# Turning back, normalizing and projecting the rows of the full attention: from the end of its own stage into rounds 0 to 4 of the local layers

**Trace summary.** How to read it: one execution, slowest core, us unless ns; L and a number is a source line. 1 busy time by engine, 2 the same in 40 slices (tenths; PEclk the granted TensorE clock), 3 DMA queues, 4 the chain that set the end, 5 groups by cost and what they waited for, 6 DMA issues and landing times. The chain is left out here.

```text
span 1221.7 us, 43428 instructions; the slowest of 8 cores (1209.7 to 1221.7 us)
## 1 busy us (share of the span) xinstructions
PE 1070.9 (88%) x17007; PEld 771.2 (63%) x17007; DVE 921.2 (75%) x2446; ACT 784.4 (64%) x1877; POOL 583.4 (48%) x958
## 2 busy tenths in 40 slices
PE   4878786799998549999859999999999999999985
PEld 2746674466666326666626777777777777777764
DVE  4589978777773359999548888888878878878841
ACT  3525431466666239999526878878878778778762
POOL 3414423123323200000038878878878878878740
PEclk9789887699998669999959999999999999999995
DMA  8580000001000154341041121221221221211100
GB/s 234 128 106 8 1 2 7 28 24 30 5 4 4 54 152 113 133 134 58 2 135 38 37 85 29 71 88 29 69 85 34 68 87 34 67 32 34 32 20 11
DMA packets 52410, 70.61 MB, mean 58 GB/s; under 512 B 13094, under 2 KB 43312, under 8 KB 51264
## 3 DMA queue, kind: packets, MB, share of 16 engines
q1 hardware_dynamic: 51224, 67.34, 20.0%
q10 hardware_dynamic: 984, 0.50, 0.2%
HBM read 48.16 MB, written 3.62 MB: 42 GB/s over the span
## 5 line engine op out<-in xcount | busy, mean ns | idle before, releaser
L753 POOL TENSOR_TENSOR w_turned<-w_tc,w_tsn 128x512 f32<-128x512 f32 x120 | 152.8, 1273 | 8.3 <-DVE w_tsn L628 8.2
L1615 ACT ACTIVATE a_prT<-a_psE 128x512 f32<-128x512 f32 (+1 forms) x192 | 100.9, 578 | 77.1 <-PE a_psE L1427 72.9
L550 ACT ACTIVATE w_pr<-w_psS,w_nmax 128x64 f32<-128x64 f32 x480 | 112.2, 317 | 42.9 <-DVE w_nmax L643 41.7
L377 PE MATMUL w_psQK<-w_wqkv,w_xsT 128*128 128x512 f32 x240 | 129.2, 621 | 9.7 <-DVE w_tsn L628 9.0
L781 POOL TENSOR_TENSOR w_qk<-w_turned,w_rn 128x512 f32<-128x512 f32 x120 | 128.0, 1067 | 8.0
L2077 DVE CUSTOM_DVE_ANT_0 c_z<-c_ps,c_bt 128x1024 f32<-128x1024 f32 x80 | 97.5, 1220 | 17.4 <-PE c_ps L1979 14.9
L2051 ACT ACTIVATE c_pr<-c_z,c_nmax 128x1024 f32<-128x1024 f32 x80 | 92.6, 1158 | 21.6 <-DVE c_nmax L2077 16.4
L518 ACT ACTIVATE w_sq<-w_psQK 128x512 f32<-128x512 f32 x120 | 72.3, 602 | 35.2 <-PE w_psQK L377 34.0
L736 POOL MEMSET w_qkT<- 128x512 f32 x1 | 0.5, 524 | 196.1 <-POOLq L81 196.1
L625 DVE TENSOR_TENSOR w_tc<-w_psQK,w_rot 128x512 f32<-128x512 f32 x120 | 81.8, 681 | 15.7 <-ACT w_sq L518 15.2
L650 DVE TENSOR_REDUCE w_zs<-w_pr 128x4 f32<-128x256 f32 x120 | 49.2, 410 | 54.4 <-ACT w_pr L550 54.2
(11 more groups left out here) (354 smaller groups left out, 2884.7 us busy)
## 6 DMA issues: line engine op xcount, KB each, us to landing
c_bt<-bias SPq DMA_DIRECT2D x16, 768.0 KB, 5.7
w_vs<-w_v SPq DMA_DIRECT2D x120, 96.0 KB, 2.1
w_wqkv<-Wqkv_dram SPq DMA_DIRECT2D x5, 1536.0 KB, 7.5
w_wo<-Wo_dram SPq DMA_DIRECT2D x6, 512.0 KB, 4.4
w_vs<-w_v SPq DMA_DIRECT2D x96, 32.0 KB, 1.9
V<-x_dram SPq DMA_DIRECT2D x4, 512.0 KB, 9.5
qst<-e_w1T_dram SPq DMA_DIRECT2D x1, 2048.0 KB, 13.3
kst<-e_w_dram SPq DMA_DIRECT2D x1, 2048.0 KB, 16.6
```

What stands on the lines that cost most here:

```text
L377: pe.matmul(psQK[:], xsT[:, WIN + t * P:WIN + (t + 1) * P], wqkv[:, b, u, 0:2 * GW], start=True, stop=True)\
L550: e = act.activation(pr[:, n % PR, c, keys], psS[:, c, keys], ACT.Exp, bias=nmax[:, n % 2, c, f:f + 1])
L753: pool.tensor_tensor(turned[:, n % 3], tc[:, n % 2].rearrange(flat), tsn[:, n % 2].rearrange(flat), ALU.add)\
L1615: act.activation(prT[:, j % 2, u, 0:width], psE[n % BANKS][:, 0:width], ACT.Exp).then_inc(s["probs"], 1)
```

**Timings so far.**

| | us |
|---|---|
| time, median of 3 runs | 1225.23 |
| time of the profiled execution | 1223.72 |
| its span, slowest core (7) | 1221.7 |
| spans of all cores | 1209.7 to 1221.7 |
| PE busy | 1070.9 (88%) |
| DVE busy | 921.2 (75%) |
| ACT busy | 784.4 (64%) |
| POOL busy | 583.4 (48%) |

**Reference program.**

```python
def _L1_attn_ref(x, w_qkv, b_qkv, w_out, b_out, w1_rpe, ...):   # 16 heads of 8, T = 1024
    ...
    scores = jnp.einsum('bhtd,bhsd->bhts', q, k) / np.sqrt(D_HEAD)
    scores = scores + _rpe_bias(T, w1_rpe, b1_rpe, w2_rpe, b2_rpe)[None]
    attn = jax.nn.softmax(scores, axis=-1)
    out = jnp.einsum('bhts,bhsd->bhtd', attn, v)
    out = jnp.transpose(out, (0, 2, 1, 3)).reshape(B, T, C)
    return out @ w_out + b_out
def _L1_ffn_ref(x, Wqkv, q_scale, k_scale, Wo, ln_g, ln_b, W1, b1, W2, b2):   # DEPTH = 6
    ...
    for i in range(DEPTH):
        x = attn_layer(shift_tokens(x), Wqkv[i], q_scale[i], k_scale[i], Wo[i]) + x
        x = ffn_layer(shift_tokens(x), ln_g[i], ln_b[i], W1[i], b1[i], W2[i], b2[i]) + x
    return x
...
xn = _layernorm(x, axis=-1)
x = x + _L1_attn_ref(xn, ...) + _L1_ffn_ref(xn, ...)
```

**Modification.** The code behind the loop of `attend_all` is taken out. `ot`, `wo`, `bo` and the row of ones now live in a `RowsOutput` that outlasts that stage, and `windowed_layers` does the work in the end of its rounds 0 to 4: in rounds 0, 1 and 2 the 20 tiles are turned back in five chunks of four (two, two and one), and VectorE takes the reciprocals and scales chunk by chunk; in round 3 the five tiles of tokens are turned and ScalarE copies them; in round 4 comes the product with `wo` and the bias, and VectorE adds to `XW`. The first local scores, in round 7, wait for the PSUM banks that this uses. The computation is the same.

```diff
+class RowsOutput:
+
+    def __init__(self, tile, w):
+        self.wo, self.bo, self.ones = tile("c_wo", [P, D]), tile("c_bo", [1, D]), tile("c_ones", [1, P])
+        self.ot = tile("c_ot", [P, H * WT // 4, P])
+        self.w = w
+
+    def loads(self):
+        return [(self.wo[:], self.w["Cwo"]), (self.bo[:], self.w["Cbo"])]
...
-def windowed_layers(nc, XF, ident, w, held):
+def windowed_layers(nc, XF, ident, w, held, XW, rows):
...
+        pairs, piece = H // 2 * WT, 4 * P // 64
+        rowz, rowsT = m.sb("rowz", [P, 2 * pairs]), m.sb("rowsT", [P, WT, P])
+        rowtok = m.sb("rowtok", [P, WT, H // 2, 2 * HD])
...
+        pback = [psO[:, 0], psO[:, 1], psS[:, 0], psS[:, 1], psO[:, 0]]
+        prow = [psO[:, 1, t * P:(t + 1) * P] if t < 4 else psS[:, 0, 0:P] for t in range(WT)]
+        prow_y = [psS[:, 1, t * P:(t + 1) * P] if t < 4 else psO[:, 0, 0:P] for t in range(WT)]
...
+            def row_back(c):
+
+                if c == 4:
+                    pe.wait_ge(s["row_tok"], 1)
+                for g in range(4 * c, 4 * c + 4):
+                    mm = pe.transpose(pback[c][:, g % 4 * P:(g % 4 + 1) * P], rows.ot[:, g], ident[:])
+                mm.then_inc(s["row_back"], 1)
+
+            def row_turn():
+                pe.wait_ge(s["row_tok"], 5)
+                for t in range(WT):
+                    mm = pe.transpose(prow[t], rowtok[:, t].rearrange("p a d -> p (a d)"), ident[:])
+                mm.then_inc(s["rowT_ps"], 1)
+
+            def row_output():
+                pe.wait_ge(s["rowT"], 2)
+                for t in range(WT):
+                    pe.matmul(prow_y[t], rowsT[:, t], rows.wo[:], start=True, stop=False)
+                    mm = pe.matmul(prow_y[t], rows.ones[:], rows.bo[:], start=False, stop=True)
+                mm.then_inc(s["row_y"], 1)
...
+                else:
+                    pe.wait_ge(s["row_sum"], 2)
...
+                if 0 <= i <= 2:
+                    for c in range(2 * i, min(2 * i + 2, 5)):
+                        row_back(c)
+                if i == 3:
+                    row_turn()
+                if i == 4:
+                    row_output()
...
+            def evacuate_rows():
+                act.wait_ge(s["rowT_ps"], 1)
+                for t, (n, at) in ((0, (4, psO[:, 1])), (4, (1, psS[:, 0, 0:P]))):
+                    act.activation(flipped(rowsT[:, t:t + n].rearrange("p t c -> p (t c)"), n),
+                                   at.rearrange("p (t c) -> p t c", c=P), ACT.Copy).then_inc(s["rowT"], 1)
...
+                if i == 3:
+                    evacuate_rows()
...
+            def row_tokens(c):
+                dve.wait_ge(s["row_back"], c + 1)
+                at = pback[c].rearrange("p (m r f) -> p m r f", r=2, f=32)
+                z = rowz[:, 2 * piece * c:2 * piece * (c + 1)]
+                dve.reciprocal(z, pback[c].rearrange("p (n f) -> p n f", f=32)[:, :, HD]).then_inc(s["row_z"], 1)
+                dve.wait_ge(s["row_z"], c + 1)
+                z = z.rearrange("p (m r a) -> p m r a", r=2, a=1)
+                for a in range(piece * c // WT, (piece * (c + 1) - 1) // WT + 1):
+                    lo, hi = max(piece * c, a * WT), min(piece * (c + 1), (a + 1) * WT)
+                    of = slice(lo - piece * c, hi - piece * c)
+                    d = dve.tensor_tensor(rowtok[:, lo - a * WT:hi - a * WT, a].rearrange("p t (r d) -> p t r d", r=2),
+                                          at[:, of, :, 0:HD], z[:, of].broadcast_to([P, hi - lo, 2, HD]), ALU.mult)
+                d.then_inc(s["row_tok"], 1)
+
+            def add_rows():
+                dve.wait_ge(s["row_y"], 1)
+                dve.tensor_tensor(XW[:, 0:4].rearrange("p t f -> p (t f)"), psS[:, 1],
+                                  XW[:, 0:4].rearrange("p t f -> p (t f)"), ALU.add).then_inc(s["row_sum"], 1)
+                dve.tensor_tensor(XW[:, 4], prow_y[4], XW[:, 4], ALU.add).then_inc(s["row_sum"], 1)
...
+                if 0 <= i <= 2:
+                    for c in range(2 * i, min(2 * i + 2, 5)):
+                        row_tokens(c)
+                if i == 4:
+                    add_rows()
...
-            pe.wait_ge(s["ot_sb"], quads)
-            for g in range(quads):
-                mm = pe.transpose(ps[:, g * P:(g + 1) * P], ot[:, g], ident[:])
-            mm.then_inc(s["back"], 1)
-            pe.wait_ge(s["otok"], 1)
-            for t in range(WT):
-                at = ps[:, TU + t * P:TU + (t + 1) * P] if t < 4 else psO[0][:, 0:P]
-                mm = pe.transpose(at, otok[:, t].rearrange("p h d -> p (h d)"), ident[:])
-            mm.then_inc(s["oT_ps"], 1)
-            pe.wait_ge(s["oT"], 2)
-            for t in range(WT):
-                y = psO[1][:, t * P:(t + 1) * P] if t < 4 else psO[0][:, P:2 * P]
-                pe.matmul(y, oT[:, t], wo[:], start=True, stop=False, skip_group_check=True)
-                mm = pe.matmul(y, ones[:], bo[:], start=False, stop=True, skip_group_check=True)
-            mm.then_inc(s["y"], 1)
...
-            act.wait_ge(s["oT_ps"], 1)
-            for t, (n, at) in ((0, (4, ps[:, TU:TU + 4 * P])), (4, (1, psO[0][:, 0:P]))):
-                act.activation(flipped(oT[:, t:t + n].rearrange("p t c -> p (t c)"), n),
-                               at.rearrange("p (t c) -> p t c", c=P), ACT.Copy).then_inc(s["oT"], 1)
...
-            by_item = ps[:, 0:quads * P].rearrange("p (n f) -> p n f", f=32)
-            pairs = lambda ap: ap.rearrange("p (a t r) f -> p a t r f", t=WT, r=2)
-            dve.wait_ge(s["back"], 1)
-            dve.reciprocal(rz[:], by_item[:, :, HD]).then_inc(s["rz"], 1)
-            dve.wait_ge(s["rz"], 1)
-            for r in range(2):
-                scale = pairs(rz[:].rearrange("p (n f) -> p n f", f=1))[:, :, :, r].broadcast_to([P, H // 2, WT, HD])
-                d = dve.tensor_tensor(otok[:].rearrange("p t (a r) d -> p a t r d", r=2)[:, :, :, r],
-                                      pairs(by_item)[:, :, :, r, 0:HD], scale, ALU.mult)
-            d.then_inc(s["otok"], 1)
-            dve.wait_ge(s["y"], 1)
-            dve.tensor_tensor(XW[:, 0:4].rearrange("p t f -> p (t f)"), psO[1][:], XW[:, 0:4].rearrange("p t f -> p (t f)"),
-                              ALU.add)
-            dve.tensor_tensor(XW[:, 4], psO[0][:, P:2 * P], XW[:, 4], ALU.add)
...
-                project_heads(nc, XK, XNW, ident, all_rows, "C", qk_parts, qst, kst, vone, True, later=rest.loads())
-                attend_all(nc, XW, ident, qk_parts, qst, kst, vone, rest, local.loads())
-            windowed_layers(nc, XNW, ident, w, local)
+                project_heads(nc, XK, XNW, ident, all_rows, "C", qk_parts, qst, kst, vone, True, later=rest.loads() + output.loads())
+                attend_all(nc, ident, qk_parts, qst, kst, vone, rest, output, local.loads())
+            windowed_layers(nc, XNW, ident, w, local, XW, output)
         add_into(nc, XW, XNW)
         block = ctx.enter_context(nc.Block())
```

More of the change, by code:

```diff
@@ L193, in __init__ @@
     def __init__(self, tile, w, bias):
-        self.wo, self.bo, self.bt = tile("c_wo", [P, D]), tile("c_bo", [1, D]), tile("c_bt", [P, 4, self.BT])
+        self.bt = tile("c_bt", [P, 4, self.BT])
         self.w, self.bias = w, bias
@@ L201, in loads @@
     def loads(self):
-        return [self.table(0), self.table(1), (self.wo[:], self.w["Cwo"]), (self.bo[:], self.w["Cbo"])]
+        return [self.table(0), self.table(1)]
+class RowsOutput:
[5 more added lines that the diff above has]
+        return [(self.wo[:], self.w["Cwo"]), (self.bo[:], self.w["Cbo"])]
 class LocalWeights:
@@ L279, in windowed_layers @@
             clamped logs guess gg xgg corr rinv qk_added qk_rot qkT qkT_sb scores maxes probs zs rz scaled prT_ps prT_sb pv
-            oT_sb y x1_full x1b shifted f_stats f_mv f_var f_rstd fn fnT_ps fnT_sb gate gelu up hidden y2 x2_full""".split()
+            oT_sb y x1_full x1b shifted f_stats f_mv f_var f_rstd fn fnT_ps fnT_sb gate gelu up hidden y2 x2_full
+            row_back row_z row_tok rowT_ps rowT row_y row_sum""".split()
         s = {n: m.sem(n) for n in names}
@@ L1907, in _, with attend_all @@
             deviation(TB - 1, 1)
-def attend_all(nc, XW, ident, qk_parts, qst, kst, vone, rest, later):
+def attend_all(nc, ident, qk_parts, qst, kst, vone, rest, output, later):
     items = H * WT
@@ L1922, in attend_all @@
         m = Memory(nc, ctx, "c_")
-        wo, bo, bt, ones = rest.wo, rest.bo, rest.bt, m.sb("ones", [1, P])
+        bt, ot, ones = rest.bt, output.ot, output.ones
         z, pr = m.sb("z", [P, 2, N]), m.sb("pr", [P, RING, N])
-        nmax, rz = m.sb("nmax", [P, 2]), m.sb("rz", [P, items])
+        nmax = m.sb("nmax", [P, 2])
         prT = m.sb("prT", [P, HELD, 2, 512])
-        ot, otok, oT = m.sb("ot", [P, quads, P]), m.sb("otok", [P, WT, H, HD]), m.sb("oT", [P, WT, P])
         ps = m.ps("ps", [P, 2 * N + 1024])
@@ L1930, in attend_all @@
```

(5 more changed lines are left out.)

**Effect.** Run time went down by 0.97%.

The changed kernel took 0.9903 of the time of the kernel before, 95% interval 0.9886 to 0.9921: 0.97% or, of 1224.19 us, 11.9 us less. The medians over all seven executions of each are 1217.34 and 1224.19 us; all ratios and comparisons here use only the executions in which neither die ran at a lower clock than the other, four of the changed kernel (1210.70 to 1217.34 us) and six of the kernel before (1223.59 to 1227.38 us). The profiled execution took 1212.24 us (1223.72 before), its span 1210.2 us (1221.7 before).

The account below looks back on a forecast made before the run. The prediction took the seam as bound by a one-engine-at-a-time chain, not throughput: -13.0 (chain) + 4.5 (product) + 0.5 (VectorE) - 2 (clock) = -10 us, about 1215 us, range 1209 to 1220 us.

Parts of the forecast that it names:

- The chain of 13.0 us goes: Between full attention and local layers, one engine works at a time before the barrier; the change removes these 13.0 us.
- Transposes and small VectorE operations in rounds 0 to 2 cost 0 to 1 us: In local rounds 0 to 2, transposes fit into TensorE's idle time; VectorE's small operations delay by 0 to 1 us.
- The product in round 4 delays the next projection by 3 to 6 us, 4.5 likely: In local round 4, ten matmul pairs take 4.9 to 7.9 us; less 2.08 us idle, the delay is 3 to 6.
- A higher clock in up to four rounds gives 0 to 4 us, 2 likely: In the first local rounds, added TensorE work may bring 2.4 GHz, saving 1 us per projection: 0 to 4, 2 likely.
- Sum: -13.0 + 4.5 + 0.5 - 2 = -10 us, 1215 us: Whole kernel: chain removed, product delay, VectorE delay and clock gain together give about 1215 us, 0.8% faster.
- The way to end slower, nothing overlaps and 3 us come on top, 1228 us: In the local rounds, in-order issue prevents overlap and transposes stay at the lower clock: about 1228 us, called unlikely.

**Why the prediction was right, and which of its terms were mis-sized.**

The main cause of the measured 0.97% (11.9 us) is that a serial chain was taken off the path. Behind the loop of the full attention one engine after another worked for 13.0 us, ahead of a barrier that the whole local stack waited for. With the same row work put back in one piece ahead of the first round, everything else as changed, the kernel took 0.9987 of the time before (0.9969 to 1.0006). With the row work left out altogether it took 0.9890 (0.9860 to 0.9920), no less than the changed kernel's 0.9903 as far as the intervals tell.

Point by point:

- **The chain of 13.0 us goes.** Right. From the last copy of the attention's output (`c_ot`) to the start of the local layers it was 13.7 us before and 0.8 us after (medians of the cores). The prediction took the chain from its ends in the timeline, not from busy times, and since every engine was idle but one, all of it counted.
- **Transposes and small VectorE operations in rounds 0 to 2 cost 0 to 1 us.** Right, at the lower end. Eight transposes took 1.91 us at the lower clock, and TensorE had waited 2.08 us there. Once the clock was up a round took 3.20 us with the transposes and VectorE's small operations in it, and 3.20 us too in the old kernel with 20 transposes added whose result nobody reads: VectorE's part delayed nothing that the traces show, though it was busy 3.85 of 4 us in one such stretch.
- **The product in round 4 delays the next projection by 3 to 6 us, 4.5 likely.** Mis-sized: on six of eight cores it cost 2.6 us (ScalarE squares once per round, and its fifth and sixth squares lay 5.84 us apart and not 3.20), seen again as 3.0 us less from the last copy of `c_ot` to the end when the product was left out. The forecast took ten pairs at the duration of one, 0.49 or 0.79 us by the clock, less 2.08 us of idleness, and then the middle between the two clocks. Three things differ. On most cores the product ran at 2.4 GHz. The durations of pairs that follow each other overlap, as two rows of the kernel before show (core 7), behind which the next pairs start at 607.97 and 612.71:

```profile
607.55 0.48 PE L2031 MATMUL c_psO<-c_bo,c_ones 1*128 1x128 f32 x2
...
611.98 0.80 PE L2030 MATMUL c_psO<-c_wo,c_oT 128*128 128x128 f32 x2
```

A pair adds 0.42 us at the higher clock and 0.73 us at the lower one, and ten took 4.1 us and not 4.9. And the 2.08 us of idleness belong to the lower clock: without the product TensorE waited 1.21 us ahead of that projection. The last two partly cancel. Where the clock fell again within the product it cost more: 7.47 us between the squares on core 1, the slowest, and 6.66 on core 5, so 4.3 and 3.5 us. For the core that sets the time the term was thus nearly met, but by a fall of the clock that the prediction did not have; that is luck.
- **A higher clock in up to four rounds gives 0 to 4 us, 2 likely.** The mechanism was right, the size too small. The three rounds from the second to the fifth squares went from 12.5 to 9.7 us, 2.8 us, and on cores 4 and 5, where the clock was up early, the round ahead of them went from 4.23 to 3.3 us. That the row work itself lifts the clock was forecast, and shown: without the row work these rounds were back at 4.15 us and the granted clock at 0.50, and 20 unread transposes in the old kernel brought three rounds down from 12.5 to 10.5 us. The Trainium skill, page "TensorE: Matmul & The Clock Gate", Part 1, says that activity releases the throttle from a throttled default; both runs agree. One part was not forecast: with the short seam the clock was still at 1.00 when the local layers began on six cores, the first projection took 1.12 to 1.67 us there and not 2.08, and the stretch up to the first squares took 3.3 us and not 4.1 (medians of the cores).
- **Sum: -13.0 + 4.5 + 0.5 - 2 = -10 us, 1215 us.** The ratio gives -11.9 us, so 1212 us, inside the range. Two of its terms were middles between the two clocks, although both hang on the same one: with the clock up, the prediction's own prices give 2.8 us for the product and -4 for the rounds, so about -14 us in all. The three terms besides the chain were to add 3.0 us from the start of the local layers to the sixth round's squares; between the slowest cores of the two profiled executions this stretch grew by 0.7 us, and by medians of the cores it shrank by 1.3 us.
- **The way to end slower, nothing overlaps and 3 us come on top, 1228 us.** That case was built, by putting the work in one piece ahead of the rounds: it came out at the old time, not above. It did not happen in the change, since the work sits behind each round's own operations, where the engines waited.

The slowest cores of the two profiled executions close the sum: the stretch from the copy to the start of the local layers went from 13.8 to 0.8 us; from there to the sixth squares from 24.6 to 25.3 us (2.9 us saved between the first and the fifth squares and 0.2 ahead of them, 3.8 us lost between the fifth and the sixth, to the product and the falling clock); the rest stayed at 578 us. That is 12.1 us less, with 0.6 us back because the copy itself came later, at 602.0 and not 601.4 us: the 11.5 us between the two spans.

By medians of the cores of the profiled executions the stage behind the copy is 15.2 us shorter, the whole only 11.9 us by the ratio. More executions narrow this down: the mean span of the eight cores was 1218.3 us over twelve of the kernel before (those run beside the experiments, 1215.3 to 1220.7) and 1203.7 us over four of the changed one (1203.0 to 1204.6), so 14.6 us. The average core gains nearly what the stage gains, and the slowest core, the one that counts, gains less. In the profiled execution it was one with the second fall of the clock; whether that is so in the others is not shown. The start of the stage adds chance: in the profile of the kernel before the copy came at 596.8 us, in that of the changed one at 598.2, and in that of the old kernel with added transposes, which is the same up to that point, at 599.8 us.

**What to carry to other kernels.**

A chain at a seam in which one engine works at a time is worth its full length, if its result is not needed by the next stage and that stage's pipeline fills with idle engines: move it there, behind each round's own operations. Size the part that doesn't fit (here ten pairs of matmuls in one round) by the idle time of the engine that it lands on, at the clock that the round will then have, and count matmuls in a row by the distance of their starts, since their durations overlap. Before the sum is made, ask what the added work does to TensorE's clock: work put into a thinly used stretch can pay for itself, as here, where leaving it out saved nothing.

**What the runs showed that was not expected.**

- Transposes that nobody reads made the local stage of the old kernel start faster: 21.5 us and not 24.3 to the sixth squares. The Trainium skill, page "TensorE: Matmul & The Clock Gate", Part 4 (PE-mode transpose), says that the full clock doesn't engage for transpose mode, which doesn't count as busy in the same way. Here the projection behind the first eight transposes took 1.12 us and not 2.08 on five of eight cores, the next one on all eight, and nothing but transposes had been added; the trace lists them as matmuls and doesn't show their mode. For this kernel the measurement decides: they lift the clock.
- The clock can fall in the middle of dense work. On core 1 of the changed kernel TensorE was busy 4.00 of 4 us in the product while the granted clock went to 0.70, and 0.50 behind it; over the 8 us ahead of the product it had been busy 4.71, at 1.00. Cores 0, 4 and 7 had been busy as much there (4.70 or 4.71 of 8 us, at 1.00) and did not fall, so what decides is open. With transposes added to the old kernel the clock fell again on every core, two or three rounds behind the round with the last of them. In the changed kernel two of eight cores were hit in the product, and paid 0.8 and 1.6 us more than the other six.
